# Row maxima split in one instruction, and attention scores with one head in each 64-partition band

## The edit

Each of the two heads that share a tile gets its own band of 64 partitions (48 rows of products and two of maxima); the keys are no longer block-diagonal, `kx` is half as long and isn't cleared, and its two rows that meet the maxima hold -1. A score matmul contracts one band; units issue the turned pass in one band and the first pass in the other, alternately, and the first pass takes two matmuls of 256 columns and two weight loads for one of 512 columns. The `qx` load and each load of maxima become two DMAs. The split of the maxima is one subtraction, of the upper half of the float32 word, read as bf16, from the whole, written to the lower half. The two products of `f_step` become instructions of another form.

```diff
-ROWS = 2 * HC * TERMS
-MROWS = 4
+ROWS = HC * TERMS
+BAND = P // 2
+MROWS = 2
...
-AT_MAX_SPLIT = ((4, 5, 6), (12, 13, 14))
+AT_MAX_SPLIT = (4, 12)
...
-        kx = sb("kx", [P, SLOTS, 2, HP, 2, T], BF16)
+        kx = sb("kx", [P, SLOTS, 2, HP, T], BF16)
         vx = sb("vx", [P, SLOTS, ST, 2, HP, 2, QC])
         mx = sb("mx", [P, 2, 2 * HP, 2])
-        m_rest = sb("m_rest", [P, 2, 2 * HP, 2])
-        m_parts = sb("m_parts", [P, 2, 2 * HP, 2, 2], BF16)
-        m_rows = sb("m_rows", [HP * MROWS, 2, T], BF16)
+        m_words = mx[:].rearrange("p b h e -> p (b h e)").bitcast(BF16).rearrange("p (b h r) -> p b h r", b=2, r=2)
+        m_rows = sb("m_rows", [HP * 2 * MROWS, 2, T], BF16)
...
+            for e in range(2):
+                top = BAND * e + ROWS
+                sp.dma_start(kx[top:top + MROWS].rearrange("r s b h t -> r (s b h) t"),
+                             minus_rows_in.unsqueeze(1).broadcast_to([MROWS, SLOTS * 2 * HP, T])
+                             ).then_inc(S["minus_loaded"], 16)
             sp.dma_start(ident[:, :], ident_in).then_inc(S["ident_loaded"], 16)
...
-            sp.wait_ge(S["kx_cleared"], 3)
-            sp.dma_start(kx[ROWS:ROWS + MROWS].rearrange("r s b h e t -> r (s b h) (e t)"),
-                         ones_rows_in.unsqueeze(1).broadcast_to([MROWS, SLOTS * 2 * HP, 2 * T])
-                         ).then_inc(S["ones_loaded"], 16)
...
             def load_maxima(pair, slot, b):
                 sp.wait_ge(S["m_stored"], 16 * (2 * pair + b + 1))
-                sp.dma_start(qx[ROWS:ROWS + MROWS, slot, b, :, :],
-                             m_scr[b].rearrange("h r t -> r h t")).then_inc(m_loaded[b], 16)
+                for e in range(2):
+                    top = BAND * e + ROWS
+                    sp.dma_start(qx[top:top + MROWS, slot, b, :, :],
+                                 m_scr[b][:, e].rearrange("h r t -> r h t")).then_inc(m_loaded[b], 16)
...
-                    sp.dma_start(qx[0:ROWS, slot].rearrange("r b h t -> r (b h) t"),
-                                 q_scr[slot].rearrange("b h e c j t -> (e c j) (b h) t")).then_inc(qkx_loaded[slot], 16)
-                    for e in range(2):
-                        half = ROWS // 2
-                        sp.dma_start(kx[half * e:half * e + half, slot, :, :, e, :].rearrange("r b h t -> r (b h) t"),
-                                     k_scr[slot][:, :, e].rearrange("b h c j t -> (c j) (b h) t")
-                                     ).then_inc(qkx_loaded[slot], 16)
+                    for rows, scr in ((qx, q_scr), (kx, k_scr)):
+                        for e in range(2):
+                            sp.dma_start(rows[BAND * e:BAND * e + ROWS, slot].rearrange("r b h t -> r (b h) t"),
+                                         scr[slot][:, :, e].rearrange("b h c j t -> (c j) (b h) t")
+                                         ).then_inc(qkx_loaded[slot], 16)
...
-            def clear_kx(slot):
-                nc.gpsimd.memset(kx[:, slot].rearrange("p b h e t -> p (b h e t)").bitcast(F32), 0.0
-                                 ).then_inc(S["kx_cleared"], 1)
-
             nc.gpsimd.memset(minus_half[:, :], -0.5)
             nc.gpsimd.memset(ones_sq[:, :], 1.0).then_inc(S["consts_ready"], 1)
-            clear_kx(0)
...
-                    clear_kx(1)
-                    clear_kx(2)
...
+            def scores_turned(u, s, k):
+
+                b, hp, e = u // 8, (u // 2) % HP, u % 2
+                band = slice(BAND * e, BAND * e + ROWS + MROWS)
+                return mm(psum[:, S2 + u % 2, T * k:T * k + T], kx[band, s, b, hp, P * k:P * k + P],
+                          qx[band, s, b, hp, :], start=True, stop=True)
+
+            def scores(v, s, bank, k):
+
+                b, hp, e = v // 8, (v // 2) % HP, 1 - v % 2
+                band = slice(BAND * e, BAND * e + ROWS)
+                return mm(psum[:, S1 + bank, T * k:T * k + T], qx[band, s, b, hp, P * k:P * k + P],
+                          kx[band, s, b, hp, :], start=True, stop=True)
...
-                                               m_parts[:, b, HP * k:HP * k + HP].rearrange("p h r e -> p (h r e)"),
+                    last = nc.tensor.transpose(misc_bf[0:HP * 2 * MROWS, P * k:P * k + P],
+                                               m_words[:, b, 2 * HP * k:2 * HP * (k + 1)].rearrange("p h r -> p (h r)"),
...
-                        n = UNITS * i + u
                         if u % 8 == 0:
-                            pe.wait_ge(m_loaded[b], 16 * (i + 1))
-                        if positive(n - 1):
-                            pe.wait_ge(S["exp_done"], n - 1)
-                        for k in range(ST):
-                            last = mm(psum[:, S2 + u % 2, T * k:T * k + T],
-                                      kx[0:ROWS + MROWS, s, b, hp, e, P * k:P * k + P],
-                                      qx[0:ROWS + MROWS, s, b, hp, :], start=True, stop=True)
-                        last.then_inc(S["s2_ready"], 1)
-                    d, v = 1 + (u + AHEAD) // UNITS, (u + AHEAD) % UNITS
+                            pe.wait_ge(m_loaded[u // 8], 32 * (i + 1))
+                        if positive(UNITS * i + u - 1):
+                            pe.wait_ge(S["exp_done"], UNITS * i + u - 1)
                     if live(i + d):
 
-                        slot, b1, hp1, k1 = (s + d) % SLOTS, v // 8, v % HP, (v // HP) % ST
-                        n = UNITS * (i + d) + v
                         if v == 0:
-                            pe.wait_ge(qkx_loaded[slot], 48 * (q + (s + d) // SLOTS + 1))
-                        if positive(n - 2):
-                            pe.wait_ge(S["max_done"], n - 2)
-                        mm(psum[:, S1 + (s + d + v) % 3, :], qx[0:ROWS, slot, b1, hp1, P * k1:P * k1 + P],
-                           kx[0:ROWS, slot, b1, hp1].rearrange("r e t -> r (e t)"),
-                           start=True, stop=True).then_inc(S["s1_ready"], 1)
+                            pe.wait_ge(qkx_loaded[(s + d) % SLOTS], 64 * (q + (s + d) // SLOTS + 1))
+                        if positive(UNITS * (i + d) + v - 2):
+                            pe.wait_ge(S["max_done"], UNITS * (i + d) + v - 2)
+                    for k in range(ST):
+
+                        for band in range(2):
+                            if band == u % 2 and live(i):
+                                done = scores_turned(u, s, k)
+                                if k == ST - 1:
+                                    done.then_inc(S["s2_ready"], 1)
+                            if band != u % 2 and live(i + d):
+                                done = scores(v, (s + d) % SLOTS, (s + d + v) % 3, k)
+                                if k == ST - 1:
+                                    done.then_inc(S["s1_ready"], 1)
...
-                        b, hp, k = v // 8, v % HP, (v // HP) % ST
+                        b, hp, e = v // 8, (v // 2) % HP, 1 - v % 2
                         dve.wait_ge(S["s1_ready"], UNITS * (i + d) + v + 1)
-                        nc.vector.tensor_reduce(mx[:, b, HP * k + hp, :],
-                                                psum[:, S1 + (s + d + v) % 3, :].rearrange("p (e t) -> p e t", e=2),
+                        nc.vector.tensor_reduce(mx[:, b, :, e].rearrange("p (k h) -> p k h", k=ST)[:, :, hp],
+                                                psum[:, S1 + (s + d + v) % 3, :].rearrange("p (k t) -> p k t", k=ST),
                                                 axis=AX.X, op=ALU.max).then_inc(S["max_done"], 1)
...
-                    for b1 in range(2):
-
-                        if not live(i + 1) or u not in AT_MAX_SPLIT[b1]:
-                            continue
-                        n, part = 2 * (i + 1) + b1 + 1, AT_MAX_SPLIT[b1].index(u)
-                        if part == 0:
-                            dve.wait_ge(S["max_done"], UNITS * (i + 1) + 8 * (b1 + 1))
-                            nc.vector.tensor_scalar(m_parts[:, b1, :, 0, :], mx[:, b1], -1.0, 0.0, ALU.mult, ALU.add
-                                                    ).then_inc(S["max_negated"], 1)
-                        if part == 1:
-                            dve.wait_ge(S["max_negated"], n)
-                            nc.vector.tensor_tensor(m_rest[:, b1], mx[:, b1], m_parts[:, b1, :, 0, :], ALU.add
-                                                    ).then_inc(S["max_rest_done"], 1)
-                        if part == 2:
-                            dve.wait_ge(S["max_rest_done"], n)
-                            nc.vector.tensor_scalar(m_parts[:, b1, :, 1, :], m_rest[:, b1], -1.0, 0.0, ALU.mult, ALU.add
-                                                    ).then_inc(S["max_split"], 1)
+                    if u in AT_MAX_SPLIT and live(i + 1):
+                        b1 = AT_MAX_SPLIT.index(u)
+                        dve.wait_ge(S["max_done"], UNITS * (i + 1) + 8 * (b1 + 1))
```

(56 more changed lines are left out.)

## What the kernel has to compute

```python
x = x + attention(layernorm(x), ctx)       # x, ctx: (32, 64, 256)
x = x + ffn(layernorm(x))
# attention: q, k = rotary(Wq x + bq), rotary(Wk ctx + bk); v = Wv ctx + bv, 8 heads of 8 channels
scores = jnp.einsum('bhtc,bhsc->bhts', q, k) / math.sqrt(K_CH)
p_attn = jax.nn.softmax(scores, axis=-1)
out = jnp.einsum('bhts,bhsc->bhtc', p_attn, v)
# ffn: bitlinear is a matmul of quantised activations and weights
h = jax.nn.silu(bitlinear(x, w1)) * bitlinear(x, w3)
return bitlinear(h, w2)
```

## The kernel as it stood

| | us |
|---|---|
| median of 3 runs | 385.69 |
| lowest, highest | 384.16, 386.16 |
| span of the profiled execution | 384.5 |
| TensorE busy | 305.4 (79%) |
| VectorE busy | 312.4 (81%) |
| ScalarE busy | 231.2 (60%) |
| GpSimd busy | 217.7 (57%) |

### Its profile

How to read it: one execution, slowest core, us unless ns; L and a number is a source line. 1 busy time by engine, 2 the same in 40 slices (tenths; PEclk the granted TensorE clock), 3 DMA queues, 4 the chain that set the end, 5 groups by cost and what they waited for, 6 DMA issues and landing times. The chain is left out here.

```text
span 384.5 us, 8405 instructions
## 1 busy us (share of the span) xinstructions
PE 305.4 (79%) x2404; PEld 145.1 (38%) x2404; DVE 312.4 (81%) x717; ACT 231.2 (60%) x499; POOL 217.7 (57%) x287
## 2 busy tenths in 40 slices
PE   2046687899989888898888989897979871799984
PEld 1032243354433443343343444343424330465552
DVE  4257979998899999999999999997859226689991
ACT  2110165687677676767767776775847862477761
POOL 6939947556585574858556585854112225255551
PEclk9999589999999999999999999999989997689995
DMA  8982652436356363535646363544611110001111
GB/s 282 270 193 85 138 139 85 100 88 129 102 114 163 92 161 95 126 108 106 161 92 151 102 126 109 106 132 98 137 36 34 34 31 29 2 28 54 41 44 55
DMA packets 68461, 40.13 MB, mean 104 GB/s; under 512 B 8372, under 2 KB 65748, under 8 KB 68436
## 3 DMA queue, kind: packets, MB, share of 16 engines
q1 hardware_dynamic: 66196, 37.21, 39.0%
q10 hardware_dynamic: 2240, 2.62, 2.7%
HBM read 24.35 MB, written 15.20 MB: 103 GB/s over the span
## 5 line engine op out<-in xcount | busy, mean ns | idle before, releaser
L721 DVE TENSOR_REDUCE mx<-psum 128x2 f32<-128x512 f32 x256 | 168.9, 678 | 15.5 <-PE psum L598 14.5
L453 ACT ACTIVATE probs<-psum 128x512 f32<-128x512 f32 x256 | 143.3, 597 | 48.3 <-PE psum L585 47.9
L598 PE MATMUL psum<-kx,qx 96*128 96x512 bf16 x256 | 100.6, 399 | 10.3 <-DMA kx<-k_scr 5.8
L585 PE MATMUL psum<-qx,kx 100*128 100x256 bf16 x512 | 99.1, 277 | 3.0 <-ACT probs L453 1.5
L551 PE MATMUL psum<-probs,vx 128*32 128x256 f32 x1024 | 81.6, 393 | 0.7 <-ACT o_raw L460 0.7
L585 PEld LDWEIGHTS psum<-qx,kx 100*128 100x128 bf16 x512 | 39.0, 98 | 63.6 <-ACT probs L453 27.7
L390 POOL TENSOR_TENSOR o_norm<-o_raw,r_den 128x512 f32<-128x512 f32 x16 | 20.3, 1270 | 33.2 <-DMA r_den<-r_scr 33.1
L551 PEld LDWEIGHTS psum<-probs,vx 128*32 128x32 f32 x1024 | 20.5, 108 | 39.2 <-issue 36.9
L598 PEld LDWEIGHTS psum<-kx,qx 96*128 96x128 bf16 x256 | 25.2, 99 | 23.7 <-DVE mx L721 12.1
L488 ACT COPY m_rows<-psum 16x256 bf16<-16x256 bf16 x32 | 11.6, 361 | 37.2 <-PE psum L560 37.2
L346 POOL TENSOR_SCALAR var_eps<-mean_var 128x1 f32<-128x1 f32 x16 | 3.1, 191 | 54.5 <-DVE mean_var L733 34.0
(11 more groups left out here) (80 smaller groups left out, 459.5 us busy)
## 6 DMA issues: line engine op xcount, KB each, us to landing
qx<-q_scr SPq DMA_DIRECT2D x16, 384.0 KB, 4.4
kx<-k_scr SPq DMA_DIRECT2D x32, 192.0 KB, 5.1
r_den<-r_scr SPq DMA_DIRECT2D x16, 256.0 KB
q_scr<-parts SPq DMA_DIRECT2D x16, 192.0 KB, 2.1
k_scr<-parts SPq DMA_DIRECT2D x16, 192.0 KB, 2.2
ctx_t<-in_ctx SPq DMA_DIRECT2D x16, 128.0 KB, 2.1
q_scr<-parts SPq DMA_DIRECT2D x16, 128.0 KB, 2.1
k_scr<-parts SPq DMA_DIRECT2D x16, 128.0 KB, 2.1
```

Source lines behind the costliest of these rows:

```text
L453: nc.scalar.activation(probs[:, (2 * s + b) % SLOTS, hp, e].rearrange("p k t -> p (k t)"), psum[:, S2 + u % 2, :], ACT.Exp, scale=float(HC ...
L585: last = mm(psum[:, S2 + u % 2, T * k:T * k + T], kx[0:ROWS + MROWS, s, b, hp, e, P * k:P * k + P], qx[0:ROWS + MROWS, s, b, hp, :], start ...
L598: mm(psum[:, S1 + (s + d + v) % 3, :], qx[0:ROWS, slot, b1, hp1, P * k1:P * k1 + P], kx[0:ROWS, slot, b1, hp1].rearrange("r e t -> r (e t) ...
L721: nc.vector.tensor_reduce(mx[:, b, HP * k + hp, :], psum[:, S1 + (s + d + v) % 3, :].rearrange("p (e t) -> p e t", e=2), axis=AX.X, op=ALU ...
```

## Measured

New time over old: 1.0149, so slower.

The changed kernel took 391.62 us (median of 4 runs, 388.48 to 393.48) against 385.71 us for the kernel before on the same chip: a ratio of 1.0149, 95% interval 1.0096 to 1.0201. It is slower by about 6 us. The profiled execution spans 390.8 us, against 384.5.

A forecast was written before the change was run, and what follows sets the result against it. The prediction took a loop through GpSimd, the SyncE queue and DMA to set the pace; -4 us early, -1 us for start and drain, and +3 us for the second maxima load made -2 us: 383.5 us, range 375 to 392.

The forecast's parts named there:

- A loop through GpSimd, SyncE and DMA: In the pipelined middle, from one `o_norm` through stores, maxima, `qx`, `kx` and `r_den` to the next: 16.94 us, setting the pace.
- VectorE just fills it: In the pipelined middle VectorE, busy 28.63 of 30 us, was taken not to set the pace.
- a second load of maxima: On the loop, one more load a pair: 0.26 us each over some 11 loop-bound pairs, about +3 us.
- a fourth issue among `qx` and `kx`: On the loop, one more DMA issue a pair, taken to cost nearly nothing since `kx` is now contiguous.
- The sum: Over the whole kernel, the predicted change in time: -4 - 1 + 3 = -2 us.
- The side named as the strongest way to be slower: Fourth issue costs 0.52 us, `r_den` later: 0.78 us in 14 pairs, about 394 us; slower by over 0.5% had 0.33.
- Some 4 us come back before the loop closes: In the first two pairs or so, where VectorE leads, two instructions fewer save 2.25 us a pair, about -4 us.
- TensorE may overlap the bands: Score matmuls of two bands may run together on TensorE; not on the loop, so given no time.

## Afterwards

### Why the prediction was wrong

The forecast was 383.5 us, two below the kernel before; measured were 391.62. It stayed inside the range given, 375 to 392 us, but close to its upper end and on the other side of the kernel before; slower by over 0.5% had been given a chance of 0.33.

**The main cause** is the loads of the score operands: the change cuts them into more DMAs and puts the second head at partition 64, and `r_den`, on which the pace of the pipeline hangs, queues behind them. The kernel before with these loads (and zero rows between the heads), but with its old three-instruction split, its block-diagonal keys and a TensorE clock of 0.99, took 397.05 us, 1.0283 times the kernel before (1.0216 to 1.0349). Ten turns of the pipeline, counted from one `o_norm` (the product that needs `r_den`) to the next, grew by 9.3 us there; with the whole change they grew by 8.35 us. With the loads cut the same way but the rows at their old partitions they grew by 2.6 us, so most of it is the place of the rows.

- *A loop through GpSimd, SyncE and DMA sets the pace, and VectorE just fills it.* Right. With `r_den` loaded ahead of `qx` and `kx`, nothing else changed, the kernel before took 378.25 us (0.9836), its ten turns 6.3 us less. With the one-instruction split alone ten turns shrank by only 1.2 us; in the changed kernel VectorE waited 19.0 us for `den_cols` between 100 and 260 us, where it had waited 1.0.
- *The loads add a second load of maxima, 3 us in all; a fourth issue among `qx` and `kx` costs nearly nothing, since `kx` is contiguous.* This step failed. Contiguous `kx` loads were issued in 0.98 us in place of 1.05, but the two of `qx` took 0.82 where one had taken 0.31: from the issue of `qx` to that of `r_den` it took 1.97 us in place of 1.52, so 0.45 us more a turn, and the second load of maxima cost 0.29 us, against 0.26 forecast. With the loads cut at the old rows the queue gave most of that back (`r_den` 5.62 us after its issue in place of 6.31; ten turns +2.6 us, about the 3 us forecast, though not for the reason given). In the changed kernel it gave nothing back (6.29 us).
- *What the prediction did not have at all:* where the rows lie. Moving the second head's rows from partitions 48 to 95 up to 64 to 111, with the same issues and bytes, raised the median landing of `kx` from 4.5 to 5.1 us and ten turns by another 6.6 us. The changed kernel has 5.0 us. The sum had put this at nothing. The side named as the strongest way to be slower, 0.78 us a turn and 394 us, had nearly the size of what came, 0.84 us a turn; that is in part luck, for its reason was the issue cost alone, and with the rows at their old place that made 0.26 us a turn.
- *On this the Trainium skill has a rule*, on the page "SBUF — State Buffer", section "Door 1: The DMA port swizzle (why `[64,N]` ≈ `[32,N]`)": DMA bandwidth depends on how many of SBUF's ports the partitions reach, and partitions 0 to 63 reach one half of them, 64 to 127 the other. By that rule rows 48 to 95 reach both halves and rows 64 to 111 only one; the 5.1 against 4.5 us agree in direction, and no run here tells the ports apart, so why the moved rows land later stays open.
- *Some 4 us come back before the loop closes, as two instructions leave VectorE, 2.25 us a pair.* The right sign, too much: the first `o_norm` came 2.67 us earlier. The new subtraction took 820 ns where the old middle instruction had taken 644, so the split saved nearer 1.9 us a pair. The split alone brought 6.9 us there, in a profile whose clock stood higher in that stretch, so what of it is VectorE's stays open.
- *TensorE may overlap the bands, and that isn't on the loop.* Both held: score matmuls started in pairs (205.31 and 205.31 us), TensorE's busy time from 100 to 280 us fell from 161.2 to 139.7 us, and the turns got longer. What the prediction did not have is the clock: 0.90 on average there, after 1.00. TensorE waited 12.4 us for `kx` there, in place of 1.6, and after the longest wait, 3.75 us, the clock stood at 0.50. Behind the loop there is a second cost, of which the clock may be a part: with `r_den` loaded first the changed kernel reached only 383.83 us, and the kernel before 378.25. By how much the clock alone slows the changed kernel was not measured, but the stretch of its ten turns from the load of the maxima to the issue of `r_den` grew by 9.35 us, more than the 8.35 of the turns as a whole.

Put together: the one-instruction split alone is worth 0.9768, the loads alone cost 1.0283 (with `qx` cleared at the start, which the change doesn't do), and their product is 1.0045; the change measured 1.0149. What is left, about 1%, has the size of the intervals; it may belong to the score matmuls and their clock, which is not shown.

### What to carry to other kernels

Before pricing a change by busy time, follow one datum round the pipeline until it comes back to its own instruction; if the turn has no gap, only what lies on it counts, and loads that stand ahead of the returning datum in the same queue lie on it. Judge a new layout by the landing times of its DMAs too, not just by the matmuls it allows. And try a change of two parts as two: here one part was a gain of 2.3% by itself and the other a loss of 2.8%.

### What the runs showed of the hardware that was not expected

- The same 768 KB in the same four DMAs landed later in partitions 0 to 47 and 64 to 111 than in 0 to 95: medians of 3.9 us for `qx` and 5.1 for `kx`, against 3.5 and 4.5.
- Cutting one load of 384 KB into two at the same rows put the load behind it 0.45 us later into the queue, but it was done no later: 7.76 us from the first issue to its use, against 7.87.
- Score matmuls of 48 and 50 rows, one band at a time, ran with a mean granted clock of 0.83 between 100 and 280 us of the profile (levels 1.2 and 2.4 GHz; 0.79 to 0.89 over the whole of four executions), though TensorE was busy for 162.9 of the 180 us; with 96 and 100 rows it was busy for 161.2 us at 1.00, and with 112 and 116 rows, zeros among them, for 154.3 us at 0.99. (Busy time is itself longer at a low clock.) The Trainium skill's page "TensorE: Matmul & The Clock Gate", section "What's actually happening", has the clock follow how busy TensorE has been; busy time as the profile counts it does not order these three runs.
- VectorE's one subtraction of 128x16 took 820 ns on average between 100 and 260 us with the change and 567 ns in the kernel with the split alone: the same instruction, in different company. Over the whole execution it was 597 and 581 ns.
